# Shared expert of two batches behind the last routing, and a deeper expert loop

**Trace summary.** How to read it: one execution, slowest core, us unless ns; L and a number is a source line. 1 busy time by engine, 2 the same in 40 slices (tenths; PEclk the granted TensorE clock), 3 DMA queues, 4 the chain that set the end, 5 groups by cost and what they waited for, 6 DMA issues and landing times.

```text
span 1030.5 us, 18723 instructions
## 1 busy us (share of the span) xinstructions
PE 931.2 (90%) x3566; PEld 569.7 (55%) x3567; DVE 550.3 (53%) x1405; ACT 276.6 (27%) x792; POOL 578.9 (56%) x548
## 2 busy tenths in 40 slices
PE   6999989889989955599999999999999999996787
PEld 1434534344444431477777777777777777774332
DVE  2873575866767475144444444444444444443697
ACT  2012313213031130133333333333333333332000
POOL 0413543874777577366666666666666666655900
PEclk9998999989998958799999999999999999999799
DMA  8932020011002005367676777777768776795998
GB/s 332 328 90 94 1 65 34 0 42 29 28 1 67 0 2 168 91 226 242 226 250 206 236 263 273 253 246 234 232 218 278 233 244 222 255 336 188 377 419 344
DMA packets 67205, 189.95 MB, mean 184 GB/s; under 512 B 19254, under 2 KB 19894, under 8 KB 67048
## 3 DMA queue, kind: packets, MB, share of 16 engines
q1 hardware_dynamic: 37080, 118.18, 31.2%
q0 software_dynamic: 30096, 71.43, 22.2%
HBM read 157.34 MB, written 51.49 MB: 203 GB/s over the span
## 4 chain that ended last, share of the span: by engine, by line
PE 68%; DVE 11%; issue 4%; DMA 4%; POOL 3%; DVEq 0%; ACT 0%; SPq 0%; POOLq 0%
PE bank L1494 26%; PE bank L1502 13%; PE bank L1489 7%; PE bank L1284 5%; PE bank L1329 4%; PE bank L1295 4%; POOL slot_table L536 3%; PE bank L1389 2%; DMA front<-y_rows 2%; PE bank L1509 2%; DMA front<-h_rows,gid 2%; PE bank L1353 1%; PE bank L1306 1%; PE bank L1554 1%; DVE seen L1067 1%
## 5 line engine op out<-in xcount | busy, mean ns | idle before, releaser
L1494 PE MATMUL bank<-wqkv,h2T 128*128 x1280 | 305.7, 382 | 0.0
L1494 PEld LDWEIGHTS bank<-wqkv,h2T 128*128 128x128 f32 x1280 | 231.5, 191 | 26.3
L588 POOL DMA_INDIRECT y_rows<-front,sid x160 | 163.4, 1022 | 144.8 <-issue 97.3
L578 POOL DMA_INDIRECT front<-h_rows,gid x165 | 168.6, 1022 | 64.1 <-issue 52.2
L1502 PE MATMUL bank<-wqkv,front 128*128 x320 | 166.0, 600 | 8.6 <-issue 6.5
L536 POOL DMA_INDIRECT slot_table<-pair,place x128 | 127.9, 999 | 63.2 <-issue 33.9
L748 ACT ACTIVATE h2T<-bank 128x512 f32<-128x512 f32 x161 | 96.1, 597 | 201.8 <-PE bank L1489 201.8
L1185 DVE SCALAR_TENSOR_TENSOR front<-bank,wgt,front 128x128 f32<-128x128 f32 x160 | 56.2, 351 | 166.1 <-ACT front L754 166.1
L1489 PEld LDWEIGHTS bank<-const,front 128*128 128x128 f32 x644 | 80.5, 142 | 105.8 <-issue 96.4
L1284 PE MATMUL bank<-wqkv,front 128*128 128x512 f32 x256 | 121.4, 626 | 18.9 <-DVEq L866 11.9
L1193 DVE COPY front<-bank 128x512 f32<-128x512 f32 x160 | 110.7, 692 | 46.5 <-PE bank L1502 32.8
(11 more groups left out here) (230 smaller groups left out, 918.4 us busy)
## 6 DMA issues: line engine op xcount, KB each, us to landing
wqkv<-in_experts SPq DMA_DIRECT2D x64, 768.0 KB
front<-y_rows SPq DMA_DIRECT2D x20, 768.0 KB, 9.6
wqkv<-y_rows SPq DMA_DIRECT2D x12, 768.0 KB, 12.7
front<-in_w_mod SPq DMA_DIRECT2D x6, 1024.0 KB, 11.1
x<-in_x SPq DMA_DIRECT2D x4, 1024.0 KB, 11.2
h_rows<-h SPq DMA_DIRECT2D x4, 1024.0 KB, 4.5
out_dram<-x SPq DMA_DIRECT2D x16, 256.0 KB, 10.1
rows_a<-mod_rows SPq DMA_DIRECT2D x12, 256.0 KB, 3.5
```

The source lines that it names most:

```text
L578: pool.indirect_dma_start(out=xg[s], out_offset=None, in_=h2_rows[:, :], in_offset=bass.IndirectOffsetOnAxis(ap=gid[:, s:s + 1], axis=0), ...
L588: pool.indirect_dma_start(out=y_rows[:, :], out_offset=bass.IndirectOffsetOnAxis(ap=sid[:, s:s + 1], axis=0), in_=yb[s % YBUFS], in_offset ...
L1494: mm = pe.matmul(bank[2 + s % 2][:, 0:GU], xT[s % 4][:, k, :], wqkv[:, bass.ds(w + k * GU, GU)], start=(k == 0), stop=(k == KC - 1))
```

**Timings so far.**

| what | value |
| --- | --- |
| time, median of 3 | 1032.63 us (1032.1 to 1035.43) |
| the profiled execution, its span | 1032.59 us, 1030.5 us |
| TensorE busy, whole span | 931.2 us, 90% |
| TensorE busy, 500 to 900 us | 394.35 of 400 us, granted clock 1.00 |
| TensorE busy, 350 to 400 us and 400 to 450 us | 34.26 and 30.28 of 50 us each, granted clock 0.76 and 0.80 |
| GpSimd busy, whole span | 578.9 us, 56% |
| share of line 536 on the chain that ended last | 3.1% |
| longest wait of TensorE between 340 and 425 us | 17.3 us, for the first gather |
| TensorE waits for modulation weights, 0 to 100 us | 8.3 us, of it 7.8 us for the first load |

**Computes.**

```python
h = _layernorm(x) * (1 + ca) + sa
x = x + ga * attention(h)                  # q, k, v, rope, sum over keys, output projection
h = _layernorm(x) * (1 + cb) + sb
topv, topi = jax.lax.top_k(h @ gate_w.T, 8)          # routing
inter_w = silu(gate) * up * W                        # per expert, 128 wide
out = einsum(inter_w, dp_w)
sh_inter = silu(h @ sh_gate_w.T) * (h @ sh_up_w.T)   # shared expert
out = out + sigmoid(h @ sh_gate1_w.T) * (sh_inter @ sh_down_w.T)
x = x + gb * out
```

**Patch.** The shared expert of batches one and two (counted from zero) leaves the batch loop and runs behind the last routing, with that of batch three. For that the transposed rows of batch one are stored to DRAM and loaded again, and the three batches have buffers and PSUM banks of their own. The sum over keys moves ahead of the last query group. In the expert loop the transposes run two tiles ahead instead of one, the down product one tile later, gathers seven ahead instead of five, and the weight addresses of the last tiles are carried over the end of a round in registers. The first loads are reordered and split, the transposes of batch zero move ahead of those of the modulation. The scatters of batch two wait after 6, 12, 17, 22 and 27 for those before to land, in place of waits for other engines.

```diff
-AHEAD = 5
+AHEAD = 7
...
+    h2t_kept = nc.dram_tensor("h2t_kept", [P, KC * SEQ], F32)
...
+        KEPT, HELD = 1, 2
+        h2T_of = {0: h2T, KEPT: hT, HELD: h2T, LAST: xn}
+        gate_banks = {0: 2, KEPT: 2, HELD: 4, LAST: 0}
+        down_banks = {0: (2, 3, 2, 3), KEPT: (2, 3, 6, 7), HELD: (4, 5, 2, 3), LAST: (0, 1, 6, 7)}
+        act_of = {0: shared_act[:, :], KEPT: shared_act[:, :], HELD: kv[:, 0, :], LAST: kv[:, 1, :]}
+        inter_of = {0: shared_inter[:, :], KEPT: shared_inter[:, :], HELD: kv[:, 2, :], LAST: kv[:, 3, :]}
...
-            load_wmod(0)
             sp.dma_start(x_tiles[:, 0:TPB, :], x_view[0]).then_inc(s_x0, 16)
+            for k in range(KC):
+                sp.dma_start(wmod[0][:, k, :], w_mod[:, k, 0:D]).then_inc(s_wmod_part[k], 16)
...
-            sp.dma_start(win[:, :, D:3 * D], w_in[:, :, D:3 * D]).then_inc(s_win[1], 16)
+            for j in range(1, 3):
+                sp.dma_start(win[:, :, j * D:(j + 1) * D], w_in[:, :, j * D:(j + 1) * D]).then_inc(s_win[j], 16)
...
+                if b == KEPT:
+                    sp.wait_ge(s_h2T, KC * (KEPT + 1))
+                    sp.dma_start(h2t_kept[:, :], h2T[:, :, :].rearrange("p c s -> p (c s)")).then_inc(s_kept, 16)
+                if b == LAST:
+                    sp.wait_ge(s_q, KC * BATCH)
+                    sp.wait_ge(s_kept, 16)
+                    sp.dma_start(hT.rearrange("p c s -> p (c s)"), h2t_kept[:, :]).then_inc(s_again, 16)
...
+            def landed(b, n):
+                pool.wait_ge(s_scat[b % 2], 16 * (TOPK * TPB * (b // 2) + n))
...
-                    scatter(b, 0, head)
+                    if b + 1 < LAST:
+                        scatter(b, 0, head)
+                    else:
+                        scatter(b, 0, head // 2)
+                        landed(b, head // 2)
+                        scatter(b, head // 2, head)
                 else:
-                    pool.wait_ge(s_woa, KC * b + 1)
-                    scatter(b - 1, head, head + 5)
-                    pool.wait_ge(s_shi, b)
-                    scatter(b - 1, head + 5, head + 10)
-                    pool.wait_ge(s_o, TPB * b + 2)
-                    scatter(b - 1, head + 10, head + 15)
-                    pool.wait_ge(s_o, TPB * b + 4)
-                    scatter(b - 1, head + 15, TOPK * TPB)
+                    for n in range(head, TOPK * TPB, 5):
+                        landed(b - 1, n)
+                        scatter(b - 1, n, n + 5)
                     scatter(b, 0, TOPK * TPB)
...
                 for s in range(ROUND):
-                    take_x(r * ROUND + s + 1, s + 1)
+                    take_x(r * ROUND + s + 2, s + 2)
...
-                        if b:
-                            shared_sum(b - 1, range(i, i + 1))
+                        if b == 1:
+                            shared_sum(0, range(i, i + 1))
...
+                    take_sums(b + 1)
                     weigh_w_out(b + 1)
-                    shared_inner(b)
+                    if b == 0:
+                        shared_inner(0)
...
+                    shared_inner(HELD)
+                    shared_sum(KEPT)
+                    shared_inner(LAST)
+                    shared_sum(HELD)
...
+                    tokens(t + AHEAD, (s + AHEAD) % ROUND)
+                    if not (isinstance(t, int) and t < 1):
+                        take_inter(t - 1, (s - 1) % 2)
+                    gated(t, s)
                     if not (isinstance(t, int) and t < 2):
                         take_y(t - 2, r if s >= 2 else r - 1, (s - 2) % ROUND)
-                    if not (isinstance(t, int) and t < 1):
-                        take_inter(t - 1, (s - 1) % 2)
-                    tokens(t + AHEAD, (s + AHEAD) % ROUND)
-                    gated(t, s)
...
-                    if b and b < LAST:
-                        shared_down(b - 1, range(i, i + 1))
+                    if b == 1:
+                        shared_down(0, range(i, i + 1))
...
-                    queries(b + 1)
-                    sum_keys(b + 1)
-                    shared_gate_up(b, range(0, 1))
-                    turn_sums(b + 1)
-                    if b + 2 < BATCH:
-                        turn_h(b + 2, range(0, 2))
-                    shared_gate_up(b, range(1, 2))
-                    if b + 2 < BATCH:
-                        turn_h(b + 2, range(2, KC))
+                    if b == 0:
...
+                    else:
+                        queries(b + 1, range(0, 3))
+                        sum_keys(b + 1)
+                        queries(b + 1, range(3, KC))
+                        turn_sums(b + 1)
+                        if b + 2 < BATCH:
+                            turn_h(b + 2)
+            shared_gate_up(KEPT)
             pe.wait_ge(s_rd, BATCH)
...
+            shared_gate_up(HELD, range(0, 1))
...
+            shared_gate_up(HELD, range(1, 2))
...
-            shared_down(BATCH - 2)
-            shared_gate_up(BATCH - 1)
-            shared_down(BATCH - 1)
+            shared_down(KEPT)
+            shared_gate_up(LAST)
+            shared_down(HELD)
+            shared_down(LAST)
...
-                w[0], loaded[0] = expert_of(r * ROUND)
+                if again:
+                    for i in range(3):
+                        w[i - 2] = pe.snap(kept[i], min_val=0, max_val=(WSLOTS - 1) * WROW)
+                    loaded[0] = pe.snap(kept[3], min_val=16, max_val=16 * EXPERTS)
+                else:
+                    w[0], loaded[0] = expert_of(r * ROUND)
                 for s in range(ROUND):
                     t = r * ROUND + s
-                    turn(t + 1, r + (s + 1) // ROUND, (s + 1) % ROUND)
+                    turn(t + 2, r + (s + 2) // ROUND, (s + 2) % ROUND)
                     pe.wait_ge(s_w, loaded[s])
                     pe.wait_ge(s_xT, t + 1)
+                    gate_up(t, s, w[s])
+                    w[s + 1], loaded[s + 1] = expert_of(t + 1)
                     if again or t >= 1:
                         turn_inter(t - 1, (s - 1) % 2)
-                    gate_up(t, s, w[s])
-                    if again and s == 0:
-                        w[-1] = expert_of(t - 1)[0]
-                    if s + 1 < ROUND:
-                        w[s + 1], loaded[s + 1] = expert_of(t + 1)
-                    if again or t >= 1:
-                        down(t - 1, (s - 1) % 2, w[s - 1])
+                    if again or t >= 2:
+                        down(t - 2, (s - 2) % 2, w[s - 2])
+                for i in range(3):
+                    pe.reg_mov(kept[i], w[ROUND - 2 + i])
+                pe.reg_mov(kept[3], loaded[ROUND])
```

More of the change, by code:

```diff
@@ L222, in build @@
         s_const = sem("s_const")
+        s_cT = sem("s_cT")
         s_small = sem("s_small")
+        s_wmod_part = [sem(f"s_wmod0_{k}") for k in range(KC)]
         s_wmod = [sem(f"s_wmod{i}") for i in range(NMOD)]
@@ L236, in build @@
         s_h2w = sem("s_h2w")
+        s_kept = sem("s_kept")
+        s_again = sem("s_again")
         s_scat = [sem("s_scat0"), sem("s_scat1")]
@@ L570, in _ @@
             pool.wait_ge(s_o, TPB * BATCH)
+            pool.wait_ge(s_shg, KEPT + 1)
             def gather(t, s):
@@ L618, in _ @@
         def _(sc):
-            sc.wait_ge(s_small, 48)
+            sc.wait_ge(s_cT, 16)
             sc.activation(silu_c[:, :], cT[:, :], ACT.Silu).then_inc(s_silu, 1)
@@ L646, in key_norms @@
                         sc.wait_ge(s_rn, b)
-                    if i == 0 and b >= 2:
-                        sc.wait_ge(s_shi, b - 1)
+                    if i == 0 and b == 2:
+                        sc.wait_ge(s_shi, 1)
                     if i or b:
@@ L655, in take_q @@
                     sc.wait_ge(s_o, TPB * b)
+                else:
+                    sc.wait_ge(s_small, 32)
                 for c in part:
@@ L669, in turned_h2 @@
             def turned_h2(b, part=range(KC)):
-                if b:
+                if b == HELD:
+                    sc.wait_ge(s_kept, 16)
+                elif b:
                     sc.wait_ge(s_shg, b)
@@ L688, in turned_h2_half @@
             def turned_h2_half(b, j):
-                sc.wait_ge(s_shg, b)
+                sc.wait_ge(s_res, TPB * BATCH)
                 for c in range(KC):
@@ L709, in shared_silu @@
                 sc.wait_ge(s_shg, b + 1)
[L710 to L713, removed]
+                if b == KEPT:
+                    sc.wait_ge(s_shi, 1)
+                sc.wait_ge(s_ksq, TPB * (2 if b == 0 else BATCH))
+                sc.activation(act_of[b], bank[gate_banks[b]][:, :], ACT.Silu).then_inc(s_shs, 1)
             norm1(0)
@@ L739, in _ @@
                     turned_h(b + 2, range(0, 2))
-                shared_silu(b)
+                if b == 0:
+                    shared_silu(0)
                 if b + 2 < BATCH:
                     turned_h(b + 2, range(2, KC))
+            for b in range(1, BATCH):
+                shared_silu(b)
             def take_x(t, s):
@@ L772, in _ @@
```

(110 more changed lines are left out.)

29 lines of the change are left out of this document (14 added, 15 removed).

**Estimate beforehand.** TensorE was taken to bound attention and expert loop, with GpSimd's 32 scatters and the slot table's reading setting the end between them. Gains of 10 + 13 = 23 us gave 1010 us, between 999 and 1022 us.

**Outcome.** Faster: a run takes 2.7% less time than it did.

The changed kernel takes 1005.32 us (median, 1004.68 to 1006.3) against 1032.37 us of before on the same chip: ratio 0.9733, 95% interval 0.9712 to 0.9755. The profiled execution took 1004.68 us, its span 1002.8 us against 1030.5.

The account below looks back on a forecast made before the run.

Parts of the forecast that it names:

- 10 + 13 us: Whole kernel: 10 us gained before the expert loop, 13 us in it (11 from registers, some 2 from deeper gathers).
- Registers save 11 us: Expert loop, round ends: carrying addresses in registers saves about 0.6 us in each of 19 rounds, 11 us.
- Deeper gathers save some 2 us of waits: Expert loop: gathers issued further ahead save some 2 us of waits near the end.
- 3 us at the start: Start of the kernel: 3 us saved, part of the last routing coming about 18 us earlier.
- 11 us and 4 us out of the paths of batches two and three: Attention: 11 us less in batch two's path, net of an exposed wait, and 4 us less before batch three's projection.
- GpSimd cannot follow and loses 8 of the 18 us: Scatters before the loop: little slack and five landing waits of about 2 us let only 10 of 18 us count.
- The shared work fits into the idle stretch: Behind the last routing: the moved shared work should fit TensorE's idle stretch before the slot table lands.
- slow case: Landing waits far over 2 us, shared work outlasting the table, 0.1 us per 160 tiles: 1045 us; slower by over 0.3%: 0.04.

**Why the prediction was right.**

The time fell by 27 us, from 1032.4 to 1005.3 us, where 1010 us was forecast with a range of 999 to 1022 us. The gain has two independent halves. With the expert loop alone put back the kernel took 1019.2 us, and the loop started as early as with the new one (408.3 against 408.8 us). So the loop is worth 14 us. Of that 12 us are the ends of the rounds of eight tiles: two address loads no longer hold TensorE up there, because one is gone and because TensorE's sequencer now works 1.55 us ahead of the products instead of 0.37 us (medians). The other 14 us lie before the loop: 7.1 us from the start of the program to batch one's projection, 7.9 us from there to the last batch's scatters by taking the shared expert out of two batches (with the sum over keys moved ahead), less 0.7 us up to the first tile. The forecast of 10 + 13 us was near the measured 14 + 14, but in both halves terms were mis-sized, and that the errors before the loop cancelled was luck.

- **Registers save 11 us, since two address loads stand at a round's end.** The price was read rightly: around the ends of 18 rounds TensorE lost 12.8 us before and loses 0.8 us after. (The forecast read its price from a step of 4.03 us over the end of a round. That step is the one behind a round's first tile, and it is 3.73 us in most rounds, which fits the 0.6 us that it counted.) The cause was half seen. With the registers alone, in the old loop, the kernel took 1015.5 us, 4 to 6 us less than with the old loop whole, and 7.4 us were left around the round ends. With the deeper order alone (transposes two tiles ahead, down one later, loads back at the round's start) it took 1011.9 us, 7 to 8 us less, and 4.3 us were left. The sequencer's rows below show what the order does.
- **Deeper gathers save some 2 us of waits.** Behind the first gather TensorE waited 2.6 us for gathers in the loop before and 2.3 us after, so 0.3 us were saved. They are a condition of the deeper order; what seven gathers would bring in the old order was not run. With five gathers ahead and all else as changed the kernel took 1470.7 us, and TensorE waited 323.9 us for gathers.
- **3 us at the start.** It was 7.1 us in the profiled execution. Batch zero's projection starts 2.9 us earlier, as forecast, without the 2.10 us wait for VectorE that stood in front of it. Of the other 4.3 us, 3.9 are the clock: that projection's 32 matmuls take 14.54 instead of 16.78 us, and one group of batch one's keys 3.70 instead of 5.40 us. The granted clock between 84 and 104 us is 0.95 of the full 2.4 GHz instead of 0.83, which mixes in stretches at 1.2 GHz. With the old start put back it is 0.83 again, and the kernel took 1012.0 us. The clock's share is loose. Six kernels share the new start. In the profiles of four of them batch one's projection began between 162.7 and 163.7 us, at clocks of 0.96 to 0.91; in the two others at 165.2 and 165.7 us, at 0.90 and 0.89. With the two old starts it began at 169.6 and 170.0 us.
- **11 us and 4 us out of the paths of batches two and three.** It was 7.9 us, and these are the terms that were most off. Batch two's projection comes only 3.0 us earlier, although two halves of gate and up of some 3.6 us each are gone from in front of it: the 16 transposes there now wait for ScalarE five times and take 5.1 us. The keys behind that projection come another 5.3 us earlier, since the down products and the wait for the shared sums are gone. Of these 5.3 us, 4.7 are lost again up to the second norm's transposes and 2.2 us won behind them, so that 2.7 us of them are left at the queries of batch three. In front of batch three's projection 3.8 us are saved, as counted: two halves of gate and up go, and a wait of 3.1 us for VectorE comes. Behind it 1.6 us are lost, where the granted clock is 0.82 instead of 0.86. With the shared work and the order of the sum over keys put back this stretch took 199.75 us, as before (199.96 us); the change took 192.04 us.
- **GpSimd cannot follow and loses 8 of the 18 us.** It loses nothing. The five waits for scatters to land cost 6.7 us instead of 10, the routing came 15 us earlier instead of 18, and GpSimd still waits 0.81 us for VectorE in front of the last batch's scatters. This error offset the one above: 18 - 8 forecast, 15 - 0.7 measured.
- **The shared work fits into the idle stretch.** It does: VectorE ends it 2.7 us before it makes the first gather's indices, and TensorE idles 14.6 us. (The slow case that the forecast feared adds up to 1032.6 + 160 x 0.1 = 1048.6 us, not to the 1045 us given.)

What the order does at a round's end is seen in TensorE's sequencer, the part of the engine that waits for semaphores, loads registers and works out addresses before the array gets its products. The timelines leave its rows out, but the traces have them. In the kernel before, it stands for 1.1 us at the wait in front of the transpose of a tile's gated product (line 1508). In the kernel after, that transpose comes behind the next tile's gate and up, and its wait (line 1581) is already met. The rows of the two waits between 450 and 880 us (count, then shortest, median and longest in ns):

```profile
L1508 PEldq EVENT_SEMAPHORE  x99: 51/1086/1666, 457.5 to 877.6; - x99
L1581 PEldq EVENT_SEMAPHORE  x119: 51/51/51, 451.7 to 878.4; - x119
```

97 of the 99 waits lasted, and each of them ended just after VectorE had made the product of the tile whose gate and up had just run (line 1185). So the sequencer is held to the pace of the tile. It works out the first address of a tile's gate and up 0.37 us (median) before these products start, in the kernel before as with the old loop and with the registers alone. In the kernel after it does so 1.55 us before, and with the order alone 1.45 us. At a round's first tile of the kernel before the lead is 0.23 us. In the round that begins at 633.37 us the sequencer is busy with the two address loads from 633.78 to 635.5 us, while gate and up end at 635.33 us, and the down product starts late:

```profile
635.90 1.12 PE L1502 MATMUL bank<-wqkv,front 128*128 x2 [0.57 <-issue]
```

With the order alone the same two loads stand at each round's start. In the 13 rounds where the lead was above 1.0 us at the first tile, the step behind it took 3.13 or 3.14 us eleven times and 3.27 and 3.29 us in the others; in the six rounds where the lead was below that, it took 3.23 to 4.13 us.

Most of the 4.7 us lost in front of the second norm's transposes are VectorE's: 2.85 us are a wait for it, and 1.7 us the group of keys behind that wait, which takes 5.40 instead of 3.70 us at a granted clock of 0.72 between 272 and 278 us. Rows of VectorE behind batch two's projection in the kernel after:

```profile
265.28 3.11 DVE L1026 TENSOR_SCALAR var<-mean_var 128x4 f32<-128x4 f32 x1
268.42 0.17 DVE L831 TENSOR_SCALAR rstd<-var 128x4 int32<-128x4 int32 x1
...
273.12 3.14 DVE L905 TENSOR_TENSOR front<-front,kcos 128x256 f32<-128x256 f32 x1
```

and of GpSimd at the same time:

```profile
265.86 1.27 POOL L544 TENSOR_TENSOR front<-xn,rows_a 128x512 f32<-128x512 f32 x1
267.08 1.27 POOL L545 TENSOR_TENSOR x<-x,rows_a 128x512 f32<-128x512 f32 x1
268.49 1.26 POOL L548 TENSOR_TENSOR x<-x,front 128x512 f32<-128x512 f32 x1
...
273.46 1.29 POOL L544 TENSOR_TENSOR front<-xn,rows_a 128x512 f32<-128x512 f32 x1
274.68 1.28 POOL L545 TENSOR_TENSOR x<-x,rows_a 128x512 f32<-128x512 f32 x1
```

A row of 4 columns takes 3.11 us where it spans two of GpSimd's residual operations, and the next one 0.17 us in the gap before the third. A product of 256 columns takes 3.14 us beside GpSimd and 0.42 us later, at 280.84 us. The kernel before has such rows in this chain too, but the one of 4 columns took 1.23 us there and came behind the shared sums. With these gone, the keys are ready earlier and wait for VectorE. The Trainium skill, "SBUF — State Buffer", section "Who interferes with whom", says that VectorE and GpSimd share a port pair as an exclusive lock: of GpSimd and a `tensor_scalar` of VectorE in a 2-port mode the second to issue waits for the first in full, and an operation of VectorE with two inputs in SBUF contends with a reading GpSimd. These rows agree in their lengths; which engine was first they do not show, as the 3.11 us row starts 0.58 us before GpSimd's. That moving the residual would win the wait back was not tried.

What stays open: the 6 us between the deeper order alone and the whole change are seen in the profile as 3.5 us around round ends, 1.0 us behind the last gate and up, where two address loads stand in front of the last down products, and 1.75 us of a later start of the loop, in code that both kernels share. How much of the last belongs to the change is not known. And undoing the start and undoing the shared work cost 6.7 and 7.5 to 10 us, together at least the 14 us before the loop. The second number also holds time that is not of the shared work: its profile is 4.8 us longer in the expert loop, whose code is the same. The spread of the clock at the start, some 3 us, can be in both numbers, and why it differs between kernels with the same start was not found.

**What to carry to other kernels.**

A price at a loop's end that the profile puts down to "issue" has two remedies: less work at the end, and an order in which the sequencer's waits are already met when it comes to them, so that it gets ahead of the products. Here the first took 5 and the second 8 of the 12 us, and only both took all. When a pipeline is made deeper, count the distance between a scatter and the gather behind it in the same queue anew: here it shrank by one tile for each of the two stages that were moved. And in a stage that alternates between engines, count against what is taken out of it the waits and the lower clock that the remaining work will meet: of 15 us counted on, 7.9 came.

**What was not expected of the hardware.**

- The stake in the gathers' lead: two tiles of lead fewer and nothing else turned a loop of 512 us into one of 973 us (409.5 to 1382.5 us). GpSimd, with 2 x 1.02 us of work per tile, then stood idle for up to 10.3 us at a time, and TensorE's granted clock in the loop fell from 1.00 to 0.82.
- The granted clock of the first stretch is worth as much as the reordered loads. Over batch zero's projection and batch one's keys the kernel after saved 3.9 us by it alone (14.54 instead of 16.78 us for the same 32 matmuls, 3.70 instead of 5.40 us for the same 8), at 0.95 and 1.00 instead of 0.83 and 0.95 of 2.4 GHz. What went before differs by a wait of 2.1 us, which the old start has in front of that projection. But the clock also differed by up to 0.07 between kernels with the same new start, so a part of the 3.9 us may not belong to the change.
- A wait of TensorE's sequencer that TensorE's own timeline does not show. In the loop before it lasted 1.1 us in most tiles while the products went on without a gap; only where the extra address load stood, at a round's end, TensorE fell idle, for 0.57 us in the round shown, and that is put down to "issue".
